# The third attention inside the loop of the first gated feed-forward, and a new order at the end of the fourth attention

**Profile.** How to read it: one execution, slowest core, us unless ns; L and a number is a source line. 1 busy time by engine, 2 the same in 40 slices (tenths; PEclk the granted TensorE clock), 3 DMA queues, 4 the chain that set the end, 5 groups by cost and what they waited for, 6 DMA issues and landing times.

```text
span 2621.5 us, 38656 instructions
## 1 busy us (share of the span) xinstructions
PE 2421.4 (92%) x13932; PEld 1596.9 (61%) x13932; DVE 1329.4 (51%) x2952; ACT 948.6 (36%) x2226; POOL 591.4 (23%) x548
## 2 busy tenths in 40 slices
PE   7997999999999988989998989988984999999998
PEld 4444776676666664446665745444653777777776
DVE  7886654754455458873321733348883322222222
ACT  2366555444555542322221212234642222222221
POOL 3233221360100103112230100024454111111111
PEclk8998999999999999999999579999995999999999
DMA  5013001030100102000001069002126112222221
GB/s 192 1 33 109 17 9 49 33 121 1 49 25 25 49 13 79 1 1 17 1 1 34 0 221 332 22 0 105 50 74 249 32 33 33 33 33 33 33 33 25
DMA packets 73755, 144.53 MB, mean 55 GB/s; under 512 B 11592, under 2 KB 62536, under 8 KB 71120
## 3 DMA queue, kind: packets, MB, share of 16 engines
q1 hardware_dynamic: 41280, 100.94, 11.3%
q0 software_dynamic: 16368, 26.23, 5.0%
q10 hardware_dynamic: 15936, 15.03, 2.0%
HBM read 107.42 MB, written 71.09 MB: 68 GB/s over the span
## 4 chain that ended last, share of the span: by engine, by line
PE 77%; DVE 11%; issue 5%; ACT 4%; DMA 1%; POOL 1%; SPq 0%; ACTq 0%; DVEq 0%; POOLq 0%
PE PS L2079 13%; PE PS L2101 7%; PE PS L2498 4%; PE PS L1475 4%; PE PS L1465 4%; PE PS L2510 4%; PE PS L1806 3%; PE PS L1817 3%; PE PS L2567 3%; PE PS L2558 3%; PE PS L2532 3%; PE PS L586 2%; PE PS L661 2%; DVE mem L1105 2%; PE PS L2603 2%
## 5 line engine op out<-in xcount | busy, mean ns | idle before, releaser
L2079 PE MATMUL PS<-mem,ctx2T 128*128 x1136 | 349.8, 461 | 2.0 <-ACT ctx2T L2142 1.2
L2079 PEld LDWEIGHTS PS<-mem,ctx2T 128*128 128x128 f32 x1136 | 211.6, 191 | 108.3 <-issue 4.1
L2261 POOL DMA_INDIRECT out_x<-xnT,moe_small x71 | 110.3, 1554 | 485.4 <-ACT xnT L2156 481.4
L2225 DVE TENSOR_TENSOR ctx2T<-PS,ctx2T 128x352 f32<-128x352 f32 x142 | 74.5, 525 | 243.3 <-PE PS L2079 243.3
L2101 PE MATMUL PS<-mem,moe_small 128*128 x852 | 195.8, 380 | 1.1 <-DVE moe_small L2233 1.1
L2101 PEld LDWEIGHTS PS<-mem,moe_small 128*128 128x128 f32 x852 | 156.7, 191 | 19.7 <-issue 1.4
L1105 DVE RECIPROCAL mem<-PS 128x512 f32<-128x512 f32 x48 | 160.8, 3350 | 10.6 <-PE PS L655 10.5
L2230 DVE COPY moe_small<-PS 128x512 f32<-128x512 f32 x71 | 49.1, 692 | 173.9 <-PE PS L2089 173.9
L1100 DVE TENSOR_REDUCE mem<-PS 128x32 f32<-128x2048 f32 x48 | 109.9, 2289 | 51.0 <-PE PS L611 50.7
L320 POOL TENSOR_TENSOR rstd<-var_eps,minus_half 128x4 f32<-128x4 f32 x25 | 25.3, 1011 | 478.9 <-DVE var_eps L276 345.0
L2883 DVE TENSOR_REDUCE moe_small<-PS 128x2 f32<-128x1024 f32 x64 | 78.5, 1226 | 102.7 <-PE PS L2558 102.7
(11 more groups left out here) (368 smaller groups left out, 4631.6 us busy)
## 6 DMA issues: line engine op xcount, KB each, us to landing
slots<-in_trash_rows SPq DMA_DIRECT2D x8, 4290.0 KB, 63.8
mem<-in_L_ffn_experts SPq DMA_DIRECT2D x8, 2176.0 KB, 14.0
xn<-unit_rows SPq DMA_DIRECT2D x15, 512.0 KB, 4.0
xn<-slots ACTq DMA_DIRECT2D x53, 130.0 KB, 2.1
x_all<-in_x SPq DMA_DIRECT2D x8, 512.0 KB, 8.3
mem<-unit_rows SPq DMA_DIRECT2D x8, 512.0 KB, 4.1
out_x<-x_all ACTq DMA_DIRECT2D x8, 512.0 KB
unit_rows<-moe_small SPq DMA_DIRECT2D x7, 512.0 KB, 2.9
```

The costliest lines, as they stand in the source:

```text
L2079: last = nc.tensor.matmul(PS[:, 1 + 2 * g + half, 0:HE], m.rowT[:, j % 2, k, :], w[:, :, at:at + HE], start=k == 0, stop=k == KD - 1)
L2261: nc.gpsimd.indirect_dma_start(s.T["out"], bass.IndirectOffsetOnAxis(s.token[:, j % 4:j % 4 + 1], 0), m.result[:, j % 4, :], None, compute ...
```

**Old kernel.**

| what | value |
|---|---|
| median of three runs | 2621.72 us |
| the profiled execution, its time | 2623.59 us |
| its span | 2621.5 us |
| PE, DVE, ACT, POOL busy | 2421.4, 1329.4, 948.6, 591.4 us |
| L1_ffn, first up projection to last down projection | 1182.65 to 1418.05 us |
| third attention, to its last addition | 1418.05 to 1527.02 us |
| PE busy and granted clock, 1182 to 1418 | 229.04 us, 1.00 |
| the same, 1436 to 1460 | 17.80 us, 0.72 |
| the same, 1460 to 1505 | 41.60 us, 0.52 |
| the same, 1505 to 1527 | 19.22 us, 0.50 |
| first transposes of the experts' stage | 2022.71 us |

**Computes.**

```python
def ffn_1(x, gamma, beta, w1, b1, w2, b2):         # L1_ffn, w1 and w2 dequantised
    h = layernorm(x) * gamma + beta                # x comes normalised already
    return x + 0.5 * (silu(h @ w1 + b1) @ w2 + b2) # 256 -> 1024 -> 256
def xattn_2(y, ctx, mask, Wq, bq, Wk, bk, Wv, bv): # L2_xattn, one head, 64 keys a batch
    q, k, v = y @ Wq.T + bq, ctx @ Wk.T + bk, ctx @ Wv.T + bv
    return softmax(where(mask == 0, -1e9, q @ k.T)) @ v
x = x + tanh(g_xattn[1]) * xattn_1(layernorm(x), ctx)
x = x + tanh(g_ffn[1]) * ffn_1(layernorm(x), ...)
x = x + tanh(g_xattn[2]) * xattn_2(layernorm(x), ctx, ...)
x = x + tanh(g_ffn[2]) * ffn_2(layernorm(x), ...)   # a recurrence over the batches
x = x + tanh(g_xattn[3]) * xattn_3(layernorm(x), ctx, ...)   # 16 heads
x = x + tanh(g_ffn[3]) * moe(layernorm(x), ...)     # 8 experts, top 2
```

**Patch.**

`L1_ffn` does, in turn i, the third attention of the batch of turn i-1 between its own matmuls: the transposes of its rows after four up blocks, its scores after six, its turned probabilities after the first down tile, its outputs after the second. In turn 0 the projections of keys, folded queries and values stand in those places. The attention of the last batch is all that is left behind the loop. The up projection uses two PSUM banks instead of four. The fourth attention's loop ends after turn 8, and what was in its last three turns is written out in another order. The diff, cut:

```diff
+                if s.name == "L1_ffn":
+
+                    for entered, at in ((s.sems["up_psum"], 1), (s.xnT_ready, 1), (s.var_ready, 2), (s.rstd_ready, 1)):
+                        sp.wait_ge(entered, at)
+                    clear_sems(sp, k + 1)
...
+def routing_bank(b):
+    return 0 if b >= B - 2 else BANK_M
+
+def logits_bank(b):
+    return 2 if b >= B - 2 else BANK_M
...
-    for n in range(s.turns):
+    for n in range(B + 1 if s.front else s.turns):
...
+    if s.front:
+        values(B - 1, 1)
+        denominators(B - 1, 1)
+        pe.wait_ge(e.x_updated, s.x_before + TB * (B - 1))
+        pe.wait_ge(m.sems["lr_ready"], B - 2)
+        for t in range(TB):
+            project_out(B - 1, t)
+        turn_y(B - 2)
+        logits(B - 2)
+        turn_y(B - 1)
+        ranks(B - 2)
+        pe.wait_ge(m.sems["lr_ready"], B - 1)
+        logits(B - 1)
+        ranks(B - 1)
...
+    if m:
+        normalised(B - 2)
+        copy_yT(B - 2)
+        normalised(B - 1)
+        copy_lr(B - 2)
+        copy_yT(B - 1)
+        ratios(B - 2)
+        copy_ranks(B - 2)
+        copy_lr(B - 1)
+        ratios(B - 1)
+        copy_ranks(B - 1)
+        residual(B - 2)
+        residual(B - 1)
...
+    if m:
+        shares(B - 3)
+        place_rows(B - 3)
+        normalise(B - 1, 1)
+        norm_stats(B - 2)
+        norm_scales(B - 2)
+        add_out(B - 1)
+        norm_stats(B - 1)
+        norm_scales(B - 1)
+        pick_experts(B - 2)
+        shares(B - 2)
+        place_rows(B - 2)
+        pick_experts(B - 1)
+        shares(B - 1)
+        place_rows(B - 1)
...
+    row_ends(B - 3)
+    scatter(B - 3, 0, TB)
+    norm_powers(B - 2)
+    scatter(B - 3, TB, 2 * TB)
+    norm_powers(B - 1)
+    for b in range(B - 2, B):
+        row_ends(b)
+        scatter(b, 0, 2 * TB)
...
 def ffn1_pe(pe, e, s):
     PS, nc = e.PS, e.nc
+    x = s.next
+
+    def up(i, n):
+        if n >= 2:
+            pe.wait_ge(s.sems["y_ready"], KF * i + n - 1)
+        for k in range(KD):
+            last = nc.tensor.matmul(PS[:, 2 + n % 2, :], s.w1[:, k, n * P:(n + 1) * P], s.hT[:, k, :],
+                                    start=k == 0, stop=k == KD - 1)
+        last.then_inc(s.sems["up_psum"], 1)
+
+    def down(i, t):
+        wait_for(pe, s.sems["added"], TB * i + t - 1)
+        pe.wait_ge(s.sems["y_ready"], KF * (i + 1))
+        for n in range(KF):
+            last = nc.tensor.matmul(PS[:, 6 + t % 2, 0:D], s.yT[:, n, t * P:(t + 1) * P], s.w2[:, n, :],
+                                    start=n == 0, stop=n == KF - 1)
+        last.then_inc(s.sems["down_psum"], 1)
+
     for i in range(B):
         pe.wait_ge(s.xnT_ready, KD * (i + 1))
-        for n in range(KF):
-            if n >= 4:
-                pe.wait_ge(s.sems["y_ready"], KF * i + n - 3)
-            for k in range(KD):
-                last = nc.tensor.matmul(PS[:, 2 + n % 4, :], s.w1[:, k, n * P:(n + 1) * P], s.hT[:, k, :],
-                                        start=k == 0, stop=k == KD - 1)
-            last.then_inc(s.sems["up_psum"], 1)
-        for t in range(TB):
-            if t == TB - 1 and i + 1 < B:
-                ffn1_front_pe(pe, e, s, i + 1)
-
-            pe.wait_ge(e.x_updated, s.x_before + TB * i + max(t - 1, 0))
-            pe.wait_ge(s.sems["y_ready"], KF * (i + 1))
-            for n in range(KF):
-                last = nc.tensor.matmul(PS[:, 6 + t % 2, 0:D], s.yT[:, n, t * P:(t + 1) * P], s.w2[:, n, :],
-                                        start=n == 0, stop=n == KF - 1)
-            last.then_inc(s.sems["down_psum"], 1)
+        for n in range(4):
+            up(i, n)
+        if i > 0:
+            xattn2_turn_rows(pe, e, x, i - 1)
+        for n in range(4, 6):
+            up(i, n)
+        if i > 0:
+            xattn2_scores(pe, e, x, i - 1)
+        for n in range(6, KF):
+            up(i, n)
+        if i == 0:
+            xattn2_keys(pe, e, x)
+        down(i, 0)
+        if i == 0:
+            xattn2_queries_of_keys(pe, e, x, 0)
+            xattn2_queries_of_keys(pe, e, x, 1)
+        else:
+            xattn2_turn_probs(pe, e, x, i - 1)
+        down(i, 1)
+        if i == 0:
+            xattn2_queries_of_keys(pe, e, x, 2)
+            xattn2_values_of_keys(pe, e, x, 0)
+        else:
+            xattn2_out(pe, e, x, i - 1)
+        down(i, 2)
+        if i == 0:
+            xattn2_values_of_keys(pe, e, x, 1)
+            pe.wait_ge(x.sems["v_ready"], B // 2)
+        else:
+            pe.wait_ge(e.x_updated, s.x_before + 2 * TB * i)
+        if i + 1 < B:
+            ffn1_front_pe(pe, e, s, i + 1)
+        down(i, 3)
...
+    def silu(i, n):
+        act.wait_ge(s.sems["up_psum"], KF * i + n + 1)
+        if n == 0:
+            wait_for(act, s.sems["down_psum"], TB * i)
+        nc.scalar.activation(s.yT[:, n, :], PS[:, 2 + n % 2, :], ACT.Silu, bias=s.b1[:, n:n + 1]).then_inc(s.sems["y_ready"], 1)
+
     front(0)
     for i in range(B):
-        for n in range(KF):
-            act.wait_ge(s.sems["up_psum"], KF * i + n + 1)
-            if n == 0:
-                wait_for(act, s.sems["down_psum"], TB * i)
-            nc.scalar.activation(s.yT[:, n, :], PS[:, 2 + n % 4, :], ACT.Silu, bias=s.b1[:, n:n + 1]).then_inc(s.sems["y_ready"], 1)
+        for n in range(4):
+            silu(i, n)
+        if i > 0:
+            xattn2_copy_rows(act, e, x, i - 1)
+        for n in range(4, KF):
+            silu(i, n)
+        if i == 0:
+            xattn2_copy_keys(act, e, x)
+        else:
+            xattn2_exponentials(act, e, x, i - 1)
+            xattn2_copy_probs(act, e, x, i - 1)
         if i + 1 < B:
             front(i + 1)
...
+        if i > 0:
+            xattn2_norm(dve, order, e, x, i - 1)
         if i + 1 < B:
             ffn1_first_norm(dve, order, e, s, i + 1)
+        if i > 0:
+            xattn2_rows(dve, e, x, i - 1)
+        if i + 1 < B:
             ffn1_second_norm(dve, order, e, s, i + 1)
             ffn1_rows(dve, order, e, s, i + 1)
-        for t in range(TB):
-            dve.wait_ge(s.sems["down_psum"], TB * i + t + 1)
-            if t == 0:
-                dve.wait_ge(s.sems["residual"], 2 * (i + 1))
-            tile = e.x_all[:, (B - 1 - i) * TB + t, :]
-            dve.scalar_tensor_tensor(tile, PS[:, 6 + t % 2, 0:D], s.half_gate, tile, ALU.mult, ALU.add)\
-                .then_inc(e.x_updated, 1)
+        if i > 0:
+            xattn2_shift(dve, order, e, x, i - 1)
+            xattn2_sums(dve, order, e, x, i - 1)
+        else:
+            xattn2_masks(dve, order, e, x)
+        add_down(i, 0)
+        add_down(i, 1)
+        if i > 0:
+            xattn2_add(dve, e, x, i - 1)
+        else:
+            xattn2_add_bias(dve, e, x, 0)
+        add_down(i, 2)
+        if i == 0:
+            xattn2_add_bias(dve, e, x, 1)
+        add_down(i, 3)
...
+        if i > 0:
+            xattn2_power(pool, e, x, i - 1)
         if i + 1 < B:
             front(i + 1)
...
+def x2_value_bank(b):
+    return (0, 0, 1, 1, 5, 5, 4, 4)[b]
+
+def xattn2_values_of_keys(pe, e, s, half):
+    for b in range(half * B // 2, (half + 1) * B // 2):
+        if b >= B // 2:
+            pe.wait_ge(s.sems["qk_ready"], 2 if x2_value_bank(b) == 5 else 3)
         for k in range(KD):
+            last = e.nc.tensor.matmul(e.PS[0:SC, x2_value_bank(b), b % 2 * D:(b % 2 + 1) * D], e.ctx2T[:, k, b, 0:SC], s.wv[:, k, :],
+                                      start=k == 0, stop=k == KD - 1)
+        if b % 2 == 1:
+            last.then_inc(s.sems["v_psum"], 1)
+
+def xattn2_turn_rows(pe, e, s, j):
+    e.pe_transpose_xn(pe, s, j, src=s.rows)
+
+def xattn2_scores(pe, e, s, j):
+    b = B - 1 - j
+    pe.wait_ge(s.sems["qk_ready"], KD + 1)
+    pe.wait_ge(s.xnT_ready, KD * (j + 1))
+    if j == 0:
+        pe.wait_ge(s.sems["v_ready"], B)
+    wait_for(pe, s.sems["shifted_ready"], j)
+    for t in range(TB):
         for k in range(KD):
+            last = e.nc.tensor.matmul(e.PS[:, X2_BANK_S, t * SC:(t + 1) * SC], e.xnT[:, k, t * P:(t + 1) * P],
+                                      s.qk[:, k, b * SC:(b + 1) * SC], start=k == 0, stop=k == KD - 1)
+    last.then_inc(s.sems["scores"], 1)
+
+def xattn2_turn_probs(pe, e, s, j):
+    pe.wait_ge(s.sems["exp_ready"], j + 1)
+    wait_for(pe, s.sems["pT_ready"], j)
+    for t in range(TB):
+        last = e.nc.tensor.transpose(e.PS[0:SC, X2_BANK_PT, t * P:(t + 1) * P], s.probs[:, t, :], e.ident)
+    last.then_inc(s.sems["pT_psum"], 1)
+
+def xattn2_out(pe, e, s, j):
+    pe.wait_ge(s.sems["pT_ready"], j + 1)
+    for t in range(TB):
+        last = e.nc.tensor.matmul(e.PS[:, t // 2, t % 2 * D:(t % 2 + 1) * D], s.probsT[0:SC, t, :], s.v[0:SC, B - 1 - j, :],
+                                  start=True, stop=True)
+        if t % 2 == 1:
+            last.then_inc(s.sems["out_psum"], 1)
+
+def xattn2_copy_rows(act, e, s, j):
+    wait_for(act, s.sems["scores"], j)
+    e.act_copy_xnT(act, s, j)
+
+def xattn2_exponentials(act, e, s, j):
```

(181 more changed lines are left out.)

53 lines of the change are left out of this document (11 added, 42 removed).

**After the run.** Faster: a run takes 1.7% less time than it did.

The changed kernel takes 2577.74 us (median of four runs, 2576.34 to 2578.78) beside 2622.71 us for the kernel before: a ratio of 0.9832, interval 0.9818 to 0.9847. That is 45.0 us less, in the forecast range of 2560 to 2584, and 6.7 us more than the forecast 2571. The profiled execution spans 2575.7 us against 2621.5.

The account below looks back on a forecast made before the run. TensorE was taken to bound the feed-forward, a VectorE, GpSimd and ScalarE chain the third attention. That attention's 109 us become 16 + 36 + 18 = 70; 2621.7 - 39 - 11 = 2571.7 us, predicted 2571, range 2560 to 2584.

Parts of the forecast that it names:

- A turn grows by 5.2 us: Merged feed-forward loop: each of seven turns grows by 4.9 us of attention matmuls plus 0.3 us, 36 us in all.
- table loads between Exp and Silu: ScalarE in the merged turn: loads of 1.28 us, mostly hidden behind the first down projection, add 0.3 us a turn.
- The third attention is not bound by TensorE, it follows a chain through VectorE, GpSimd and ScalarE: Kernel before, third attention: its 109.0 us follow a chain through three other engines, and the granted clock falls to 0.52.
- The projections: Third attention's one-time projections, merged into the feed-forward: they cost about 16 us.
- The last batch: Third attention's last batch, behind the merged loop: it stays serial, about 18 us.
- The end of the fourth attention: Last projection comes first, normalising precedes the seventh batch's statistics; the kept chain starts some 11 us earlier, saving 11 us.
- something taken back: End of the fourth attention: the seventh batch's logits and ranks can take back a little of the gain.
- a landing at 2018.1: Kernel before, end of the fourth attention: the chain from 1987.8 ends when the last scatter's DMA lands at 2018.1.
- 39 + 11 = 50: Total saving: 39 us from the third attention (109 becomes 70) and 11 us from the fourth attention's end.
- The rival that would have made it slower: In-order VectorE or ScalarE queue stalls TensorE some 7 us in seven turns, clock falls, about 2630 us; slower 0.02.

**Why the prediction was right, and where its steps missed.**

The direction was right and the time of 2577.7 us lay in the range. The forecast saving was 50 us and the measured one 45.0.

**Main cause: between the feed-forward's matmuls the third attention costs only its own TensorE work, and that at the full clock.** The attention took 109.0 us as a stage of its own, 1418.05 to 1527.02. Now it takes 15.0 us in turn 0, 7 x 5.22 = 36.5 in the other turns and 20.1 for the last batch: 71.6, which is 37.3 us less in the stretch. The merged loop alone, without the new order in the fourth attention, gave 37.0 us (2586.86 against 2623.86). With four extra matmuls in each of seven turns the stretch grew by their full 24.1 us, and with 23 us of extra VectorE work behind the exponentials it did not grow at all. So a batch's attention costs there what its matmuls cost, 4.97 us at a granted clock of 1.00, and the chain through VectorE, GpSimd and ScalarE costs nothing until the last batch.

**A turn grows by 5.2 us: right, by a partly wrong sum.** 4.9 us for the attention's matmuls were forecast and 4.97 measured. The other 0.3 was put down to table loads between Exp and Silu. These came, 13 of 1.283 us each, and hid: the wait ahead of the down projection stayed at 0.86 us. The rest, 0.25 us, is matmuls that run longer behind others (3.65 us instead of 3.46 for the down tile behind the outputs, 3.50 instead of 3.44 for the up blocks behind the scores). The Trainium skill, "ScalarE: Activation LUTs", What ACT_TABLE_LOAD costs, gives about 1283 ns for a load and some 1380 ns of drain on top. The load agrees with this trace's 1283 ns; the drain does not show. In the kernel before, the attention's only load runs from 1448.97 for 1.28 us and Exp starts at 1450.27, 0.02 us after its end. In the changed kernel Exp starts 0.65 us after the load that ends at 1247.02, and that is a wait for VectorE's last shift, which ends at 1247.64.

**"The third attention is not bound by TensorE, it follows a chain through VectorE, GpSimd and ScalarE": this step failed.** Before the change, from 1462 to 1505 us, a turn of the third attention was 10.78 us at the half clock, and TensorE worked in all of it but 0.31 us (L329 transposes, L1662 outputs, L1646 scores, L1653 turned probabilities, L1745 VectorE's addition of the outputs):

```profile
1484.02 2.30 PE L329 MATMUL PS<-consts,xn 128*128 128x128 f32 x8 [0.31 <-DVE xn L282]
1486.25 3.78 PE L1662 MATMUL PS<-mem 64*128 x8
1488.48 0.88 DVE L1745 SCALAR_TENSOR_TENSOR x_all<-PS,mem,x_all 128x256 f32 x2 [0.46 <-PE PS L1662]
1489.96 3.67 PE L1646 MATMUL PS<-mem,xnT 128*128 x16
1493.43 1.06 PE L1653 MATMUL PS<-consts,mem 128*64 128x128 f32 x4
1494.79 2.30 PE L329 MATMUL PS<-consts,xn 128*128 128x128 f32 x8 [0.31 <-DVE xn L282]
```

2.30 + 3.78 + 3.67 + 1.06 = 10.8 us. The waits go both ways: TensorE waits 0.31 us for the normalised rows, and VectorE waits 0.46 and 0.83 us for TensorE's outputs. The chain of waits through GpSimd, from which the step was argued, consisted there mostly of "issue". At the full clock the step would have held, with a turn of 9.65 us set by VectorE's chain. The total survived, because it was built from TensorE's durations in the merged loop and not from this claim.

**How much of the 37 us is the clock's?** Neither the clock nor the overlap gives them alone. With extra matmuls in the kernel before, the clock rose from 0.52 to 0.90 in the steady turns and the stage fell only to 103.7 us, a turn at the full clock to 9.65, where VectorE's chain holds it: 5 us, at most 9. The overlap at the half clock is an estimate, as no run has it: of the 109.0 us of the stage TensorE was busy 16.2 + 17.8 + 41.6 + 19.2 = 94.8 us, so hiding every wait at these durations would give at most 14. Together that is 23 at most, and 37 were measured. The full clock halves the matmuls' time (4.97 us for a batch instead of 10.8), and the overlap is what lets the stage shrink with them, as the chain that took 9.65 us then has a merged turn of 34.75 us to run in.

**Turn 0 and the last batch: sizes.** The projections cost 15.0 us, forecast 16. The last batch cost 20.1 us, from 1471.01 to 1491.14, forecast 18, a figure given without a sum: TensorE sits idle for four microseconds of statistics first, and all its 10.8 us of matmuls then run at the half clock (granted clock 0.57 in that stretch). That is the term that was most too small. In the sum the loop gave 37.3 instead of 39.

**The end of the fourth attention: mechanism right, 10.5 us for the 11 forecast.** The forecast was that the last batch's projection, put first, starts earlier by about 11 us and the chain behind it with it. The last batch's projection no longer waits for the seventh batch's transposes and logits: it starts 6.6 us after the seventh's projection ends, where it was 17.2. The new order alone made the kernel 9.7 us faster. The slots, the places of the last rows, came even 12.6 us earlier, but 2.2 us of that turned into a new wait: SyncE told TensorE that the experts' weights were there only behind its wait for the last scatter, and GpSimd issues the sixteen scatters of the last two batches one behind the other, 1.27 us apart within a batch, the last at 1975.21. With that signal put ahead of the wait, the experts' projection started at 1976.13 instead of 1978.44 and the kernel took 2574.48 us. Before the change this gate was hidden behind the load of the rows. The forecast had reckoned with something taken back, but by logits and ranks. It also took a landing at 2018.1 for the last scatter's; the last of that batch's eight was issued only at 2018.35, and the first rows were being loaded from 2018.93, so the end of the scatters did not set the experts' start.

**The rest of the 5 us.** Forecast were 39 + 11 = 50. The two stretches gave 37.3 + 10.5 = 47.8 in the profiled executions; 2.0 us were lost outside the change, 1.4 of them ahead of it. Eight traces, of kernels that are alike up to there, put the feed-forward's start between 1182.1 and 1185.6 us, so 1.4 us is within the spread between executions. No run settles where it comes from.

**The rival that would have made it slower**, an in-order queue of VectorE or ScalarE that stalls TensorE by some 7 us in each turn, did not occur. It was not far: in the turn from 1228.60, Exp is done at 1248.09 and the transposes of its result start at 1249.39, so 1.3 us were left.

**What to carry to other kernels.**

A stage that is a chain over four engines can cost as little as its matmuls when it is cut up and laid between the matmuls of a stage that TensorE fills; count it by the matmuls' durations at the clock of the host stage, and count the last batch, which had nothing to hide behind here, at the half clock. The clock and the overlap are not two gains to be added: here either alone was worth at most 9 and 14 us, and both together 37. Before saying what bounds a stage, add up TensorE's durations over one turn at the clock it was granted. When a reordering moves one signal forward, look for the next gate in each in-order queue behind it, that of the queue that only passes messages too.

**What the runs showed of the hardware that was not expected.**

TensorE can be busy nearly all the time and stay at the half clock: in the kernel before, each turn from 1462 to 1505 us had it busy but for some 0.3 of 10.78 us, and the granted clock from 1460 to 1505 was 0.52. With extra matmuls ahead of the first turn and in each turn, the clock was 0.90 in the same window and the stage got shorter although it had more to do. It was 0.52 there too from 1497 to 1507 us, with TensorE busy for 10.00 of 10 us. What brings the one or the other about, the runs do not show.

Here VectorE's operations with two inputs in SBUF took longer while GpSimd worked on SBUF. In the merged loop two of the shifts (the steps that mask the scores and subtract their maximum) take 2.46 and 2.00 us where they took 0.42 in the stage of its own, and they end within 0.3 us of the GpSimd operation beside them:

```profile
1242.45 2.42 POOL L1712 TENSOR_TENSOR mem<-mem 128x1024 f32<-128x1024 f32 x1
1242.69 2.46 DVE L1908 TENSOR_TENSOR mem<-mem 128x256 f32<-128x256 f32 x1
...
1244.94 2.41 POOL L1714 TENSOR_TENSOR x_all<-x_all,mem 128x1024 f32<-128x1024 f32 x1
...
1245.18 0.42 DVE L1910 TENSOR_REDUCE mem<-mem 128x4 f32<-128x256 f32 x1
1245.64 2.00 DVE L1912 TENSOR_TENSOR mem<-mem 128x256 f32<-128x256 f32 x1
```

The reduction between them, with one input, keeps its 0.42 us. The Trainium skill, "SBUF — State Buffer", SBUF: two separate sides, says that VectorE and GpSimd share a pair of ports as an exclusive lock, which a VectorE operation with two SBUF inputs also needs beside a GpSimd operation that reads SBUF. This trace agrees: the two long operations end 0.28 and 0.29 us after the GpSimd operation beside them. It cost 3.6 us of a turn's slack on the way to Exp, and no time: TensorE's only wait in the turn is the 0.86 us for the last silu.

In the stretch from the second feed-forward to the first routing logits, which no kernel here changed, the traces fall into two groups, 310.5 to 311.4 us and 314.0 to 314.3. The granted clock differs at the beginning of the fourth attention: in the 25 us from about 195 us after the second feed-forward's start it was 1.00 in two traces of the short group and 0.86 to 0.93 in three of the long. The difference of some 3 us is as much as a small change is worth, so the stretch around a change says more than the total.
